# First tile's expert products in plain float32, activations loaded first, weight splits moved from GpSimd to VectorE, 128-row bias operands

### What is the reference?

```python
x = x + tanh(g_xattn) * wkv(time_decay, time_first, k=layernorm(x), v=ctx)   # recurrence over 256 steps, per channel
n = layernorm(x)                                      # [4096, 512], float32
logits = n @ gate_w.T                                 # 8 experts, top 2, weights renormalized -> combine
down   = einsum('td,ebd->teb', n, wd) + bd            # 8 experts x 128
h      = gelu(down) * combine[:, :, None]
out    = einsum('teb,edb->td', h, wu) + combine @ bu + gelu(n @ ws_d.T + bs_d) @ ws_u.T + bs_u
x = x + tanh(g_ffn) * out
```

### What was edited?

For the first tile the down products, and for the first two tiles the up products, are one plain float32 product each, on the weights as loaded (`wd_raw`, `wu_raw`) and on unsplit activations (`n_all`, `h_all`). The splits of the weights come later: all high parts on ScalarE, all low parts on VectorE, none on GpSimd. The loads put x and ctx of the first tiles ahead of the weights. The down bias operands are 128 rows (two hold data, the rest are zero), the up bias operand 128 rows (64 with data or padding). The two float32 halves of the down bias are made in a small tile and moved into place by two DMAs. Routing has fewer steps; the gate's factor is applied at the end. VectorE does all of the quotient. The `keep_warm` matmuls are fewer (4, 12 and 3 of 128 float32 columns for 24, 9 and 1 of 512). The orders on all engines are changed to match.

```diff
@@ loads (sync)
             load_x(0)
             sp.dma_start(sm[:, :], smalls).then_inc(small_in, 16)
             load_ctx(0)
+            load_x(1)
+            load_ctx(1)
+            sp.dma_start(bd_raw[:, :], bias_down).then_inc(bd_in, 16)
+            load_x(2)
             load_down(0)
-            load_x(1)
-            sp.dma_start(bd_raw[:, :, :], bias_down.rearrange("p (k c) -> p k c", k=2)).then_inc(bd_in, 16)
-            load_ctx(1)
             load_down(1)
-            load_x(2)
+            load_ctx(2)
             load_down(2)
+            load_x(3)
             load_up(0)
...
+            sp.wait_ge(bd_zero, 1)
+            for k, (half, ready) in enumerate(((bd_hi, bd_hi_done), (bd_lo, bd_lo_done))):
+                sp.wait_ge(ready, 1)
+                sp.dma_start(bd[k:k + 1, NE:].rearrange("o (n b) -> o n b", b=BOT).bitcast(F32), half[:, :].bitcast(F32)).then_inc(bd_done, 16)
@@ TensorE
-            def keep_warm(n, cols=C):
+            def keep_warm(n):
                 for _ in range(n):
-                    nc.tensor.matmul(up_ps[:, 0:cols], wd_hi[:, 0:P], wd_hi[:, 0:cols], start=True, stop=True)
+                    nc.tensor.matmul(up_ps[:, 0:P], ident, ident, start=True, stop=True)
...
+            def down_first(g):
+                acc = down_ps[:, g, 0:GROUP[g]]
+                pe.wait_ge(wd_in[g], 16)
+                if g == 1:
+                    pe.wait_ge(x1_done, 1)
+                for c in range(NC):
+                    pe.wait_ge(n_all_done, c // 2 + 1)
...
+                    nc.tensor.matmul(acc, n_all[:, c, :], wd_at(wd_raw, g, c), start=(c == 0), stop=False)
+                pe.wait_ge(bd_done, 32)
+                pe.wait_ge(pm_done, 2)
+                add_bias(g)
...
             def up(t, g):
...
+                if t < SPLIT_UP:
+                    if t == 0:
+                        pe.wait_ge(wu_in[g], 16)
+                    if g == NG - 1:
+                        add_shares(t)
+                    for i in at:
+                        last = nc.tensor.matmul(up_ps[:, :], h_all[:, i, :], wu_raw[:, i, :], start=(i == 0),
+                                                stop=(i == NH - 1))
+                    last.then_inc(up_done, 1)
+                    return
...
-            keep_warm(24)
+            keep_warm(12)
             transpose_y(0)
-            transpose_front(1)
-            keep_warm(9)
+            transpose_front(1, 0)
+            transpose_front(1, 1)
+            keep_warm(3)
             transpose_normed(0)
-            keep_warm(1)
-            for t in range(NT):
+            for g in range(NG):
+                if g == 2:
+                    transpose_front(2, 0)
+                    transpose_front(2, 1)
+                down_first(g)
@@ VectorE, around the first norm and the weights
             residual(0)
             stats2(0)
-            scan(1, 0)
+            carry(1)
             norm(0)
+            scan(1, 0)
...
+            for c in range(NC):
+                down_low(0, c)
+            norm_lo(1)
...
+            for c in range(NC):
+                down_low(1, c)
+            finish(0)
+            for c in range(NC):
+                down_low(2, c)
...
+            for i in range(3):
+                up_low(i)
+            finish(1)
...
@@ VectorE, routing
-                V.tensor_copy(topf[:, t, :], topi[:, t, 0:2]).then_inc(gate_step, 1)
+                V.tensor_scalar(first[:, t, :], iota, topi[:, t, 0:1], None, ALU.is_equal).then_inc(gate_step, 1)
                 dve.wait_ge(gate_step, base + 5)
-                for k in range(2):
-                    V.tensor_scalar(oh[:, t, k, :], iota, topf[:, t, k:k + 1], tg[:, 2:3], ALU.is_equal,
-                                    ALU.mult).then_inc(gate_step, 1)
...
@@ GpSimd: every down_low, up_low, den_times_recip and the low part of bd taken out
-            down_low(0, 0)
-            down_low(0, 1)
...
+            Q.memset(pm[:, :].bitcast(F32), 0.0).then_inc(pm_done, 1)
+            Q.memset(parts[:, :, :, :].bitcast(F32), 0.0).then_inc(parts_zero, 1)
+            Q.memset(share[:, :, 0], 2.0).then_inc(share0_done, 1)
```

More of the change, by code:

```diff
@@ L22 @@
 SLOT = P + 1
-KB = 3 * NH
+KB = 64
+SPLIT_UP = 2
 EPS = 1e-5
@@ L63, in build @@
         wu_lo = sb("wu_lo", [P, NH, C], F32R)
[L64 to L68, removed]
+        bu_raw = sb("bu_raw", [KB, C])
+        bu = sb("bu", [P, C], F32R)
+        bd_raw = sb("bd_raw", [NH, BOT])
+        bd_hi, bd_lo = sb("bd_hi", [NH, BOT], F32R), sb("bd_lo", [NH, BOT], F32R)
+        bd = sb("bd", [P, sum(GROUP)], F32R)
+        pm = sb("pm", [P, P], F32R)
         sm = sb("sm", [P, N_SMALL])
@@ L96, in build @@
         lg, top = sb("lg", [P, NT, NE]), sb("top", [P, NT, 8])
-        topi, topf = sb("topi", [P, NT, 8], U32), sb("topf", [P, NT, 2])
+        topi = sb("topi", [P, NT, 8], U32)
         gap, th = sb("gap", [P, NT]), sb("th", [P, NT])
-        oh, both = sb("oh", [P, NT, 2, NE]), sb("both", [P, NT, 2, NE])
+        first, both = sb("first", [P, NT, NE]), sb("both", [P, NT, 2, NE])
         share = sb("share", [P, NT, NH])
-        parts = sb("parts", [P, NT, 3, NH], F32R)
+        parts = sb("parts", [P, NT, 2, KB // 2], F32R)
         front_ps = ps("front_ps", [P, NC, 2, P])
@@ new lines, in front_part, with transpose_first @@
+            def front_part(t, half, k):
+                src = (cv, pk)[k]
+                for c in (2 * half, 2 * half + 1):
+                    last = nc.tensor.transpose(front_ps[:, c, k, :], src[:, t, c * P:(c + 1) * P], ident)
+                return last
+            def transpose_first():
+                for half in range(2):
+                    pe.wait_ge(p_done, half + 1)
+                    front_part(0, half, 1)
+                for half in range(2):
+                    pe.wait_ge(pv_done, half + 1)
+                    front_part(0, half, 0).then_inc(pT_done, 1)
@@ L227, in transpose_y, with transpose_front @@
+            def transpose_front(t, half):
+                pe.wait_ge(nd_done, NC * (t - 1) + 2 * half + 2)
+                if t < 2:
+                    pe.wait_ge(pv_done, parts_to(t))
+                else:
+                    pe.wait_ge(pv_late, t - 1)
+                front_part(t, half, 1)
+                front_part(t, half, 0).then_inc(pT_done, 1)
             def transpose_y(t):
-                pe.wait_ge(y_done, parts_to(t))
                 if t >= 1:
                     pe.wait_ge(gelu_done, NG * (t - 1) + 2)
-                for c in range(NC):
-                    last = nc.tensor.transpose(down_ps[:, 1, c * P:(c + 1) * P], nd[:, t % 2, c, 0, 0:P], ident)
+                for part, (a, b) in enumerate(PARTS[t]):
+                    pe.wait_ge(y_done, parts_to(t, part))
+                    for c in range(a, b):
+                        last = nc.tensor.transpose(down_ps[:, 1, c * P:(c + 1) * P], nd[:, t % 2, c, 0, 0:P], ident)
@@ L255, in down_high_products @@
                 if g == 2:
-                    pe.wait_ge(n_lo_done, t + 1)
-                if t == 0:
-                    pe.wait_ge(wd_hi_done, 2 * g + 1)
+                    pe.wait_ge(n_lo_done, t)
+                if t == 1:
+                    pe.wait_ge(wd_hi_done, 2 * g + 2)
                 for c in range(NC):
[L260 to L264, removed]
-                    nc.tensor.matmul(acc, n_hi[:, c, :], wd_at(wd_hi, g, c), start=(c == 0), stop=False)
-                    nc.tensor.matmul(acc, n_hi[:, c, :], wd_at(wd_lo, g, c), start=False, stop=False)
[L268 to L278, removed]
+                    nc.tensor.matmul(acc, n_hi[:, c, :], wd_at(wd_hi, g, c), start=(c == 0), stop=False)
+                pe.wait_ge(n_lo_done, t)
+                for c in range(NC):
+                    nc.tensor.matmul(acc, n_lo[:, c, :], wd_at(wd_hi, g, c), start=False, stop=False)
+                for c in range(NC):
+                    if g == NG - 1 and c == NC // 2:
+                        transpose_h(t, 0)
+                    if t == 1:
+                        pe.wait_ge(wd_lo_done, NC * g + c + 1)
+                    nc.tensor.matmul(acc, n_hi[:, c, :], wd_at(wd_lo, g, c), start=False, stop=False)
+                add_bias(g)
             def transpose_h(t, g):
@@ L289, in transpose_shares @@
             def transpose_shares(t):
-                pe.wait_ge(parts_step, 3 * t + 3)
-                pe.wait_ge(h_lo_done, NG * t + 1)
+                pe.wait_ge(parts_step, 2 * t + 2)
+                pe.wait_ge(h_out_done, NG * t + 1)
+                if t >= SPLIT_UP:
+                    pe.wait_ge(h_lo_done, low_to(t, 0))
                 nc.tensor.transpose(hT_ps[0:KB, t % 2, GROUP_H:GROUP_H + P],
@@ L294, in transpose_shares, with add_shares @@
                                     ident)
[L296 to L305, removed]
+            def add_shares(t):
+                pe.wait_ge(combT_sb, t + 1)
+                if t == 0:
+                    pe.wait_ge(bu_done, 1)
```

(252 more changed lines are left out.)

286 lines of the change are left out of this document (87 added, 199 removed).

### What did one profiled run look like?

How to read it: one execution, slowest core, us unless ns; L and a number is a source line. 1 busy time by engine, 2 the same in 40 slices (tenths; PEclk the granted TensorE clock), 3 DMA queues, 4 the chain that set the end, 5 groups by cost and what they waited for, 6 DMA issues and landing times.

```text
span 111.8 us, 1309 instructions; the slowest of 8 cores (109.8 to 111.8 us)
## 1 busy us (share of the span) xinstructions
PE 90.5 (81%) x418; PEld 71.9 (64%) x418; DVE 80.7 (72%) x169; ACT 50.1 (45%) x96; POOL 41.1 (37%) x49
## 2 busy tenths in 40 slices
PE   0682993089899608997899999999999999999970
PEld 0662781087588407785577679868888868888830
DVE  0334999978999998969999895898899423734120
ACT  4596039119576805975207765524822220322200
POOL 1202578707999872549824520200430200200000
PEclk9998599755999985599999999999999999999999
DMA  3799999981000000000000200000200002000002
GB/s 96 143 301 324 336 324 307 367 290 52 3 6 0 0 0 0 0 0 3 0 0 2 92 0 6 0 0 0 94 0 6 0 0 94 3 0 0 0 0 94
DMA packets 2782, 8.23 MB, mean 74 GB/s; under 512 B 315, under 2 KB 443, under 8 KB 2774
## 3 DMA queue, kind: packets, MB, share of 16 engines
q1 hardware_dynamic: 2776, 8.15, 22.8%
HBM read 7.10 MB, written 1.05 MB: 73 GB/s over the span
## 4 chain that ended last, share of the span: by engine, by line
PE 46%; DVE 36%; DMA 7%; issue 5%; POOL 2%; SPq 1%; DVEq 0%
DMA xs<-x 7%; PE up_ps L327 7%; PE up_ps L316 7%; PE up_ps L303 7%; DVE nd L573 6%; PE hT_ps L286 5%; PE down_ps L265 5%; PE down_ps L275 4%; DVE nd L580 4%; PE down_ps L266 4%; DVE nd L603 3%; PE down_ps L278 2%; PE down_ps L232 2%; DVE topf L648 2%; POOL rs L803 2%
## 5 line engine op out<-in xcount | busy, mean ns | idle before, releaser
L265 PE MATMUL down_ps<-wd_hi,n_hi 128*128 128x384 f32 (+1 forms) x48 | 17.2, 359 | 0.5 <-ACT n_hi L406 0.5
L266 PE MATMUL down_ps<-wd_lo,n_hi 128*128 128x384 f32 (+1 forms) x48 | 16.3, 339 | 0.0
L821 POOL TENSOR_TENSOR wd_lo<-wd_raw,wd_hi 128x384 fp32r<-128x384 f32 (+1 forms) x10 | 11.8, 1204 | 5.0 <-DVE wd_hi L543 5.0
L214 PE MATMUL up_ps<-wd_hi 128*128 128x512 f32 x34 | 11.2, 491 | 2.3 <-DVE wd_hi L543 2.3
L826 POOL TENSOR_TENSOR wu_lo<-wu_raw,wu_hi 128x512 fp32r<-128x512 f32 x8 | 11.3, 1435 | 2.5 <-ACT wu_hi L445 2.5
L316 PE MATMUL up_ps<-wu_hi,h_hi 128*128 128x512 f32 x36 | 11.9, 442 | 0.0
L275 PE MATMUL down_ps<-wd_hi,n_lo 128*128 128x384 f32 (+1 forms) x48 | 11.3, 347 | 0.2 <-DVE n_lo L633 0.2
L327 PE MATMUL up_ps<-wu_hi,h_lo 128*128 128x512 f32 x36 | 11.4, 426 | 0.0
L214 PEld LDWEIGHTS up_ps<-wd_hi 128*128 128x128 f32 x34 | 8.3, 251 | 4.4 <-DVE wd_hi L543 2.5
L573 DVE TENSOR_TENSOR_SCAN nd<-decay_row,nd 128x516 f32<-128x516 f32 x8 | 10.9, 1360 | 0.2
L303 PE MATMUL up_ps<-wu_lo,h_hi 128*128 128x512 f32 x36 | 10.9, 414 | 0.0
(11 more groups left out here) (91 smaller groups left out, 172.1 us busy)
## 6 DMA issues: line engine op xcount, KB each, us to landing
wu_raw<-w_up SPq DMA_DIRECT2D x3, 768.0 KB, 16.2
wd_raw<-w_down SPq DMA_DIRECT2D x2, 768.0 KB, 11.2
xs<-x SPq DMA_DIRECT2D x4, 256.0 KB, 9.0
cv<-ctx SPq DMA_DIRECT2D x4, 256.0 KB, 11.0
out<-xs SPq DMA_DIRECT2D x4, 256.0 KB, 2.0
wd_raw<-w_down SPq DMA_DIRECT2D x1, 784.0 KB, 7.7
sm<-smalls SPq DMA_DIRECT2D x1, 137.0 KB, 2.7
bu_raw<-bias_up SPq DMA_DIRECT2D x1, 108.0 KB
```

The lines of the kernel that those rows point to most:

```text
L214: nc.tensor.matmul(up_ps[:, 0:cols], wd_hi[:, 0:P], wd_hi[:, 0:cols], start=True, stop=True)
L265: nc.tensor.matmul(acc, n_hi[:, c, :], wd_at(wd_hi, g, c), start=(c == 0), stop=False)
L266: nc.tensor.matmul(acc, n_hi[:, c, :], wd_at(wd_lo, g, c), start=False, stop=False)
L821: Q.tensor_tensor(wd_at(wd_lo, g, c), wd_at(wd_raw, g, c), wd_at(wd_hi, g, c).bitcast(F32), ALU.subtract).then_inc(wd_lo_done, 1)
```

### What were the times without the change?

| | us |
|---|---|
| time, median of 3 runs | 113.99 |
| lowest, highest | 113.33, 119.02 |
| span of the profiled execution (slowest core, core 2) | 111.8 |
| spans of the 8 cores | 109.8 to 111.8 |
| PE busy | 90.5 (81%) |
| DVE busy | 80.7 (72%) |
| ACT busy | 50.1 (45%) |
| POOL busy | 41.1 (37%) |

### What was predicted before the run?

Bound by a chain through VectorE to about 42 us, then by TensorE. Gains of 7, 2 and 3 less 1.6, 2.9 and 1.5 gave 6 us; up to 2.5 from half clock made it 8: 106 us, range 101 to 111.

### Faster or slower?

New time over old: 1.043, so slower.

The changed kernel took 118.39 us (median of 6 runs, 118.16 to 119.54) against 114.03 us for the kernel before: the ratio is 1.043, 95% interval 1.034 to 1.052, so it is slower. For the kernel before that span is 111.1 us and for the changed kernel 113.0 us: a typical core lost 2 us, the slowest core, which sets the time, more.

What follows compares the result with a forecast made beforehand.

Steps and rivals of the forecast that it cites:

- The chain at the front: Up to the first gate logits: without GpSimd's splits slowing VectorE, logits come near 28.5 us, 7 us earlier.
- The closing of the idle 3 us after the first logits: TensorE's idle 39 to 42 us mostly closes, 2 us counted; the half-clock stretch behind it gives up to 2.5 us.
- The prices on TensorE: Plain float32 products at 0.65 and 0.87 us cost 1.6 and 2.9 us more; cheaper bias additions give 3 us back.
- The splits on VectorE: VectorE gets some 20 low parts, about 9 us, mostly in tiles two and three; 1.5 us allowed for new waits.
- The term of 1.5 us: Allowance for new waits from VectorE's low parts, mostly made in the second and third tile.
- The strongest way to the other side: First tile's plain float32 at half clock costs 12 us, splits delay the second: near 117 us; slower by over 2%: 0.05.

### Why was the prediction wrong?

I forecast 106 us (101 to 111) and a faster kernel, with a chance of 0.88, and 0.05 for slower; it took 118.39 us and was slower by 4.3%. The main cause of the outcome is the order of ScalarE's and VectorE's instructions around the splits of the up weights: in the third tile TensorE waits 1.1 us for a copy that stands behind nine weight copies on ScalarE, then 5.0 us for the fourth tile's quotient, which stands behind the nine low parts on VectorE, then works some 5.6 us at a granted clock of 0.53, then waits 2.3 us for the norm that follows from that quotient. The third tile takes 27.1 us where it took 16.9. With the quotient alone moved ahead of the last four low parts the kernel took 112.09 us. With the same operations in another order (quotient, residual and norm ahead of low parts, the normed copy ahead of six of the weight copies, the up bias split early) it took 101.82. With the splits of the up weights taken out, and the quotient still behind the third scaling, TensorE waited 3.0 us for it.

- The chain at the front, 7 us shorter, logits near 28.5 us: right. They came at 27.5, 8.0 us earlier, in spite of a transfer of the bias that TensorE waited 3.1 us for and that I had left out of the sum.
- The closing of the idle 3 us after the first logits, of which I counted 2, and up to 2.5 us from its half clock: wrong. The old hole of 4.1 us closed, and two new ones opened in the first tile, 3.1 us for the bias transfer and 3.1 us for the split of the up bias, which VectorE makes behind four weight splits and the low part of the normed data. On the slowest core each is followed by more than 5 us at a granted clock of 0.50. From the logits to the end of the first tile's up products it took 25.7 us for 20.75, on the fastest core 21.9. With the split of the up bias moved early, alone, the kernel took 114.16 us, 4.2 less.
- The prices on TensorE, 0.65 and 0.87 us for a plain float32 product and a bias addition down from 0.37 us to a product's length: right, 0.65, 0.88 and 0.18. Plain float32 is not the cause of the loss: with all four tiles' up products in it, and the splits gone, the kernel took 112.93 us.
- The splits on VectorE, about 9 us "mostly in the second and third tile while TensorE is busy", with 1.5 us allowed for new waits: this is the step that failed. The work was near enough (twelve parts at about 0.5 us and nine at 0.6, some 11 us), and VectorE is in fact less busy than before, 73.2 us for 80.7. But I placed it by busy share, not by queue. These queues run in order, so what matters is which instruction TensorE will need next and what stands in front of it. The term of 1.5 us measured 1.1 + 5.0 + 2.3 us of waits in the third tile, and with the half clock between them that tile grew by 10.2 us. The down weights' twelve low parts, made from 43.7 to 55.8 us at the end of the first tile and the start of the second, held up only the split of the up bias: the second tile had no such waits and was 1.0 us shorter.
- The strongest way to the other side, plain float32 at half the clock in the first tile and then splits that hold up the second tile, near 117 us: the number was close, partly by luck. It put 12 us on the first tile, where the stretch behind the logits grew by 5.0 us on the slowest core (and its half clock followed waits, not the plain products), and a hold-up on the second tile, which got 1.0 us shorter. The hold-up came one tile later, from the up weights and not from the down weights. A loss through splits that hold up TensorE deserved more than 0.05.

The Trainium skill, PSUM — Partial Sum Buffer, Engine vs sequencer instructions, says that the queues of ScalarE, VectorE and GpSimd are strictly first in, first out. The trace agrees: for 2.5 us VectorE stands before the low part of the normed data, while high parts of the up weights that it could split have been ready since the first of them was written at 67.8 us.

GpSimd was no way out. With only the low parts of the up weights put back on it the kernel took 118.88 us: three of VectorE's short routing instructions then took 1.07 to 1.30 us instead of 0.23, and TensorE waited 3.5 us for the quotient and a new 2.0 us for the first scaled h.

### What carries over to other kernels?

When a change moves background work to another engine, don't ask whether that engine has the time; walk its queue and ask, for each instruction that TensorE will wait for, what now stands in front of it. Put deferred work behind the operations that feed TensorE's next wait, in small pieces, and count a wait of TensorE at its length plus what the half clock behind it costs. On eight cores price it on the core that fares worst: here one early wait of 3.1 us was worth 2.9 us on a typical core and 4.2 us of the time.

### What did the runs show of the hardware?

- GpSimd's subtractions slow VectorE's instructions, short ones too: 8 elements per partition took 1.07 to 1.30 us for 0.23, and a split of 512 columns on VectorE took 1.75 us beside GpSimd and 0.68 without.
- A bias addition that contracts over 2 rows occupied TensorE for 0.37 us, the same over 128 rows, 126 of them zero, 0.18 us.
- Two transfers of 4.5 KB, issued last on a queue with the weights (at 12.06 and 14.39 us), were both there only at 26.70 us, 12.3 us after the second was issued.
- With the same program the half-clock stretches lie differently on the cores: behind the same wait of 3.1 us for the up bias three cores of one launch ran at full clock and five at half for a time. The wait for the bias transfer differed (1.0 to 3.5 us). Spans ran from 111.5 to 116.4 us, and mean clocks from 0.939 to 0.897.
